# Two mixture layers of a two-layer decoder: gate and adapter columns ahead of the dense product, their parts made in the loops before, and weight parts of layer 1 made further ahead

## What was changed

The columns of a mixture's weights are divided otherwise: the 138 adapter and gate columns (`head`) come as the small load, and the 512 dense columns as the streamed batch. The high and low parts of the small weights are made within the loops of the layer before. TensorE does `head` of a tile, transposes the next tile and does the dense product while VectorE routes, tile by tile; the raised adapter output is accumulated in the dense product's own bank. The top-two comparison has one subtraction and one comparison with a floor in place of two comparisons, a product and a sum, and the shift by the maximum goes into the exponential. The parts of `a1_q0` are made in the loop of `x0`, those of `a1_q1` ahead of the loop of `a1`. In the loops of `a1` and `x1` the weight parts are asked for further ahead, and `f1`'s dense weights are split in the last step of `x1`'s loop.

```diff
-        return ["f0_w", "a1_k"] if u + 2 == X0_GROUPS else ["a1_v"]
+        return ["f0_w", "a1_k"] if u + 2 == X0_GROUPS else ["a1_v", "a1_q0"]
...
             w.split_high(act, names[-1], 3)
+            if u == X0_GROUPS - 4:
+                small.high(act, 0)
+                small.high(act, 1)
...
             w.split_low(pool, names[-1], 3)
+            if u in (X0_GROUPS - 4, X0_GROUPS - 3):
+                small.low(pool, u - X0_GROUPS + 4)
...
-FIRST = D - ER - GATE
-REST = D - FIRST
+HEAD = ER + GATE
...
+Parts = namedtuple("Parts", "gh gl uh ul high low made")
+def mixture_parts(stack, k, tag, inputs):
+    nc = k.nc
+    (graw, uraw, _, _, _), loaded = inputs
...
+    gh, gl, uh, ul = sb("gh", [P, KT, HEAD]), sb("gl", [P, KT, HEAD]), sb("uh", [P, D]), sb("ul", [P, D])
+    splits = ((graw, gh, gl), (uraw, uh, ul))
+    m = semaphores(k, tag + "p", "w_hi w_lo")
+    def high(act, i):
+        raw, rounded, _ = splits[i]
+        act.wait_ge(loaded, 64)
+        nc.scalar.activation(rounded[:], raw[:], ACT.Copy).then_inc(m.w_hi, 1)
+    def low(pool, i):
+        raw, rounded, rest = splits[i]
+        pool.wait_ge(m.w_hi, i + 1)
+        nc.gpsimd.tensor_tensor(rest[:], raw[:], f32(rounded[:]), ALU.subtract).then_inc(m.w_lo, 1)
+    return Parts(gh, gl, uh, ul, high, low, m.w_lo)
...
     def gpsimd(pool):
         norm.inverse_roots(pool)
-        for i, (raw, high, low) in enumerate(splits):
-            pool.wait_ge(m.w_hi, i + 1)
-            nc.gpsimd.tensor_tensor(low[:], raw[:], f32(high[:]), ALU.subtract).then_inc(m.w_lo, 1)
         pool.wait_ge(loaded, 64)
         for t in range(tiles):
             pool.wait_ge(norm.m.tr, t + 1)
             nc.gpsimd.tensor_tensor(rows[:, t], rows[:, t], bias[:], ALU.add).then_inc(m.bias_done, 1)
-        for name in beside[:1]:
-            w.split_low(pool, name, 3)
+    def exponentials(act, t):
+        act.wait_ge(m.nmax_done, t + 1)
+        nc.scalar.activation(e[:, t], logits(t), ACT.Exp, bias=nmax[:, t:t + 1]).then_inc(m.exp_done, 1)
+    def raised_high(act, t):
+        act.wait_ge(m.ht_ready, t + 1)
+        nc.scalar.activation(hth[:, t], HB[t][:, 0:P], ACT.Copy, scale=SCALING).then_inc(m.ht_hi, 1)
     def scalar(act):
+        norm.high(act, 0)
+        exponentials(act, 0)
+        if thresholded:
+            act.wait_ge(m.nthr_done, 1)
+            nc.scalar.activation(ez[:], GB[0][:, ER + NE:ER + NE + 1], ACT.Exp, bias=nthr[:],
+                                 scale=-1.0).then_inc(m.ez_done, 1)
+        if tiles > 1:
+            norm.high(act, 1)
+        if tiles > 1:
+            exponentials(act, 1)
         for t in range(tiles):
+            raised_high(act, t)
+        for name in beside:
             w.split_high(act, name, 3)
+    def largest(dve, t):
+        dve.wait_ge(m.head_ready, t + 1)
+        nc.vector.tensor_reduce(nmax[:, t:t + 1], logits(t), AX.X, ALU.max, negate=True).then_inc(m.nmax_done, 1)
+    def raised_low(dve, t):
+        dve.wait_ge(m.ht_hi, t + 1)
+        nc.vector.scalar_tensor_tensor(htl[:, t], HB[t][:, 0:P], SCALING, f32(hth[:, t]), ALU.mult,
+                                       ALU.subtract).then_inc(m.ht_lo, 1)
+    def top_two(dve, t):
+        LINKS = 6
+        at = t * LINKS
+        dve.wait_ge(m.exp_done, t + 1)
+        own = e[:, t].unsqueeze(2).to_broadcast([P, NE, NE])
+        other = e[:, t].unsqueeze(1).to_broadcast([P, NE, NE])
+        nc.vector.tensor_tensor(diff[:, t], other, own, ALU.subtract).then_inc(m.link, 1)
+        dve.wait_ge(m.link, at + 1)
+        nc.vector.tensor_tensor(more[:, t], diff[:, t], floor[:], ALU.is_gt).then_inc(m.link, 1)
+        dve.wait_ge(m.link, at + 2)
+        nc.vector.tensor_reduce(over[:, t], more[:, t], AX.X, ALU.add).then_inc(m.link, 1)
+        dve.wait_ge(m.link, at + 3)
+        nc.vector.scalar_tensor_tensor(rank[:, t], over[:, t], 1.5, e[:, t], ALU.is_lt, ALU.mult).then_inc(m.link, 1)
+        dve.wait_ge(m.link, at + 4)
+        nc.vector.tensor_reduce(total[:, t:t + 1], rank[:, t], AX.X, ALU.add).then_inc(m.link, 1)
+        dve.wait_ge(m.link, at + 5)
+        nc.vector.reciprocal(inv[:, t:t + 1], total[:, t:t + 1]).then_inc(m.link, 1)
+        dve.wait_ge(m.link, at + LINKS)
+    def over_threshold(dve):
...
+    def weighted(dve, t):
+        nc.vector.scalar_tensor_tensor(experts(hw[:, t]), experts(GB[t][:, 0:ER]), inv[:, t:t + 1],
+                                       rank[:, t].unsqueeze(2).to_broadcast([P, NE, RANK]), ALU.mult,
+                                       ALU.mult).then_inc(m.hw_done, 1)
+    def vector(dve):
         if thresholded:
+            dve.wait_ge(loaded, 64)
+            nc.vector.tensor_scalar(nthr[:], thr[:], -1.0, None, ALU.mult).then_inc(m.nthr_done, 1)
+            boundary(dve, before, norm)
             norm.low(dve, 0)
-        if thresholded:
-            dve.wait_ge(m.a_ready, 1)
-            logits = AB[0][:, ER:ER + GATE].unsqueeze(1)
+            largest(dve, 0)
+            over_threshold(dve)
+            weighted(dve, 0)
+            raised_low(dve, 0)
+            return
+        before.output(dve, 0)
+        norm.moments(dve, 0)
+        norm.normalise(dve, 0)
+        before.output(dve, 1)
+        norm.moments(dve, 1)
+        norm.low(dve, 0)
+        norm.normalise(dve, 1)
+        largest(dve, 0)
+        norm.low(dve, 1)
+        dve.wait_ge(loaded, 64)
+        top_two(dve, 0)
+        weighted(dve, 0)
+        largest(dve, 1)
+        raised_low(dve, 0)
+        top_two(dve, 1)
+        weighted(dve, 1)
+        raised_low(dve, 1)
+    def output(dve, t):
+        dve.wait_ge(m.bias_done, t + 1)
+        dve.wait_ge(m.y_ready, t + 1)
+        nc.vector.tensor_tensor(rows[:, t], YB[t][:], rows[:, t], ALU.add).then_inc(m.y_done, 1)
+    def tensor(pe):
+        def head(t, then=None):
+            return norm.products(pe, t, GB[t][:, 0:HEAD], [(gh[:, kt], gl[:, kt]) for kt in range(KT)], then)
+        def base(t):
+            tok = slice(t * P, (t + 1) * P)
+            products(nc, YB[t][:], [(k.xh[:, kt, tok], k.xl[:, kt, tok], *w.parts(weights, kt)) for kt in range(KT)],
+                     stop=False).then_inc(m.base_ready, 1)
+        def raise_weighted(t):
+            pe.wait_ge(m.hw_done, t + 1)
+            nc.tensor.transpose(HB[t][:, 0:P], hw[:, t], k.ident[:]).then_inc(m.ht_ready, 1)
+        def up(t):
+            pe.wait_ge(m.ht_lo, t + 1)
+            products(nc, YB[t][:], [(hth[:, t], htl[:, t], uh[:], ul[:])], start=False).then_inc(m.y_ready, 1)
+        norm.transpose(pe, 0)
+        pe.wait_ge(small.made, 2)
+        head(0).then_inc(m.head_ready, 1)
+        if tiles > 1:
+            norm.transpose(pe, 1)
+        w.wait(pe, weights)
+        base(0)
+        if tiles > 1:
+            head(1).then_inc(m.head_ready, 1)
+            raise_weighted(0)
+            base(1)
+            up(0)
+            raise_weighted(1)
+            up(1)
...
     def second_half(p):
-        return ahead[2 * p]
-    def first_half(p):
-        return ahead[2 * p - 1]
+        return ahead[2 * p + 1]
+    def next_half(p):
+        return ahead[2 * p + 2]
...
-        w.split_low(pool, "a1_q1", 3)
+        w.split_low(pool, *ahead[0])
         for p in range(STEPS):
-                w.split_low(pool, *second_half(p - 1))
+                w.split_low(pool, *next_half(p - 1))
...
-            if p:
-                w.split_low(pool, *first_half(p))
-        w.split_low(pool, *ahead[-1])
+            w.split_low(pool, *second_half(p))
...
+        w.split_high(act, *ahead[0])
...
+            if p < STEPS:
+                w.split_high(act, *second_half(p))
             if 1 <= p < STEPS + 1:
                 i = p - 1
-                w.split_high(act, *first_half(p))
...
-            if p < STEPS:
-                w.split_high(act, *second_half(p))
+            if p + 1 < STEPS:
+                w.split_high(act, *next_half(p))
...
-        return f"x1_o{p // 2}", p % 2 * 2 + 1
+        return (f"x1_o{p // 2}", p % 2 * 2 + 1) if p < STEPS else ("f1_w", KT - 1)
...
+        w.split_low(pool, *ahead(0))
-            if p:
-                w.split_low(pool, ahead(p - 1)[0], ahead(p - 1)[1] - 1)
+            if p + 1 < STEPS:
+                w.split_low(pool, ahead(p + 1)[0], ahead(p + 1)[1] - 1)
...
-            if p:
-                w.split_low(pool, *ahead(p - 1))
-        w.split_low(pool, *ahead(STEPS - 1))
-        w.split_low(pool, "f1_w", 3)
+            w.split_low(pool, *ahead(p + 1))
+            if p in (STEPS // 2, STEPS // 2 + 1):
+                small.low(pool, p - STEPS // 2)
...
+        w.split_high(act, *ahead(0))
...
             if p < STEPS:
-                w.split_high(act, *ahead(p))
-        w.split_high(act, "f1_w", 3)
+                w.split_high(act, *ahead(p + 1))
+            if p == STEPS // 2 - 1:
+                small.high(act, 0)
+                small.high(act, 1)
...
+                small = mixture_parts(early, k, "f0", f0_inputs)
...
```

(120 more changed lines are left out.)

10 lines of the change are left out of this document (3 added, 7 removed).

## The program it belongs to

```python
# L0 mixture (f0): top 2 of 8
result = x @ W_base.T + b_base
probs  = softmax(x @ W_gate.T)
top_p, top_i = top_k(probs, 2);  top_p /= sum(top_p)
h  = einsum('bnd,erd->bner', x, A)
hw = h * route_w[..., None]
out = result + einsum('bner,eor->bno', hw, B)

# L1 mixture (f1): all experts whose gate is over a threshold
gate = softmax(xf @ W_gate.T)
thr  = sigmoid(xf @ W_thr + b_thr) * 0.125
w = relu(gate - thr);  w /= sum(w) or 1
out = base + einsum('ner,ne,eor->no', h, w, B_w) * 2

x = layernorm(x + a0(x));  x = layernorm(x + x0(x, ctx));  x = layernorm(x + f0(x))
x = layernorm(x + a1(x));  x = layernorm(x + x1(x, ctx));  x = layernorm(x + f1(x))
```

## Where the time went without the edit

| | |
|---|---|
| time, median of 3 | 539.81 us (538.27 to 541.63) |
| the profiled execution | 540.63 us, span 538.8 us on the slowest core (534.3 to 538.8 over the cores) |
| granted TensorE clock, mean of a core | 0.937 to 0.957 |
| TensorE matmul busy | 474.8 us, 88% |
| VectorE / ScalarE / GpSimd busy | 278.4 / 290.0 / 315.8 us |
| chain that ended last | TensorE 69%, VectorE 11%, ScalarE 7%, GpSimd 6% |
| `f0`: first product to last output added | 216.9 to 239.0 us of the span |
| `f1`: first product to last output added | 522.3 to 534.0 us |

### Its profile

One profiled execution on the slowest core, in us unless ns is written; L12 is line 12 of the kernel. 1 busy time (PEld: TensorE's weight loads), 2 busy tenths in 40 slices (PEclk: granted clock), 3 DMA queues, 4 the chain that ended last, 5 costly groups with the idle time before them and its releaser, 6 DMA issues.

```text
span 538.8 us, 8486 instructions; the slowest of 8 cores (534.3 to 538.8 us)
## 1 busy us (share of the span) xinstructions
PE 474.8 (88%) x2982; PEld 395.9 (73%) x2982; DVE 278.4 (52%) x609; ACT 290.0 (54%) x793; POOL 315.8 (59%) x281
## 2 busy tenths in 40 slices
PE   2779996999999996749998999999878999999964
PEld 2657663767777764538997989998666999999843
DVE  1278726265555554672456655556545354444524
ACT  2588723465555561323585677775812476566630
POOL 1088945355555584632196968778831095765961
PEclk9599997999999987958998999999999999999976
DMA  7994114744444446000029234242440246441000
GB/s 196 334 223 141 33 69 126 265 158 161 154 156 154 162 150 234 0 0 1 2 74 317 92 145 149 86 158 85 150 156 1 76 160 235 157 165 71 2 0 19
DMA packets 12825, 67.60 MB, mean 125 GB/s; under 512 B 2672, under 2 KB 3184, under 8 KB 5232
## 3 DMA queue, kind: packets, MB, share of 16 engines
q1 hardware_dynamic: 12784, 67.06, 37.2%
HBM read 66.80 MB, written 0.26 MB: 124 GB/s over the span
## 4 chain that ended last, share of the span: by engine, by line
PE 69%; DVE 11%; ACT 7%; POOL 6%; issue 4%; DMA 2%; SPq 1%; POOLq 0%; ACTq 0%; DVEq 0%
PE bank L54 44%; PE bank L1739 5%; POOL w_low L164 4%; PE bank L805 2%; PE bank L797 2%; ACT w_high L150 2%; PE bank L1761 2%; DMA w_raw<-in_a_wq 2%; DVE a_ol L1417 1%; PE bank L239 1%; PE bank L833 1%; PE bank L625 1%; PE bank L258 1%; PE bank L264 1%; PE bank L610 1%
## 5 line engine op out<-in xcount | busy, mean ns | idle before, releaser
L164 POOL TENSOR_TENSOR w_low<-w_raw,w_high 128x512 fp32r<-128x512 f32 x159 | 203.5, 1302 | 51.4 <-ACT w_high L150 51.4
L150 ACT ACTIVATE w_high<-w_raw 128x512 fp32r<-128x512 f32 x152 | 87.1, 632 | 5.8 <-DMA w_raw<-in_a_wq 5.8
L54 PE MATMUL bank<-xT_high,w_high 128*128 128x256 f32 (+1 forms) x176 | 51.5, 293 | 4.9 <-DVE w_low L167 4.8
L1289 POOL TENSOR_TENSOR a_pb<-a_pb,a_rinv 128x512 f32<-128x512 f32 (+1 forms) x32 | 25.8, 828 | 43.9 <-DVE a_rinv L1404 43.8
L54 PE MATMUL bank<-xT_low,w_high 128*128 128x256 f32 (+1 forms) x176 | 50.8, 289 | 0.0
L54 PE MATMUL bank<-xT_high,w_low 128*128 128x256 f32 (+1 forms) x176 | 50.7, 288 | 0.0
L1593 POOL TENSOR_TENSOR x_pb<-x_pb,x_rinv 128x640 f32<-128x640 f32 x16 | 20.0, 1253 | 37.5 <-DVE x_rinv L1702 37.5
L1342 ACT ACTIVATE a_pb<-bank,a_nmax 128x256 f32<-128x256 f32 x64 | 26.4, 418 | 25.8 <-DVE a_nmax L1396 24.6
L54 PEld LDWEIGHTS bank<-xT_high,w_high 128*128 128x128 f32 x176 | 34.2, 194 | 6.0 <-DVE w_low L167 5.1
L54 PE MATMUL bank<-w_high,a_oh 128*128 128x512 f32 x72 | 30.5, 424 | 6.7 <-DVE a_ol L1418 5.9
L54 PEld LDWEIGHTS bank<-xT_low,w_high 128*128 128x128 f32 x176 | 34.3, 195 | 0.1
(11 more groups left out here) (280 smaller groups left out, 1359.3 us busy)
## 6 DMA issues: line engine op xcount, KB each, us to landing
w_raw<-in_x_wq SPq DMA_DIRECT2D x16, 1024.0 KB, 5.9
w_raw<-in_x_wo SPq DMA_DIRECT2D x16, 1024.0 KB, 5.5
w_raw<-in_a_wo SPq DMA_DIRECT2D x9, 1024.0 KB, 5.9
w_raw<-in_a_wq SPq DMA_DIRECT2D x8, 1024.0 KB, 6.1
w_raw<-in_x_wk SPq DMA_DIRECT2D x3, 1024.0 KB, 18.6
w_raw<-in_x_wv SPq DMA_DIRECT2D x3, 1024.0 KB, 5.2
w_raw<-in_f_w SPq DMA_DIRECT2D x2, 1024.0 KB, 5.3
w_raw<-in_a_wk SPq DMA_DIRECT2D x1, 1024.0 KB, 5.2
```

The costliest lines, as they stand in the source:

```text
L54: last = nc.tensor.matmul(out, lhsT, rhs, start=start and i == 0, stop=stop and i == len(passes) - 1, skip_group_check=cover)
L150: self.nc.scalar.activation(self.high[:, slot, c], raw, ACT.Copy).then_inc(self.m.high_act, 1)
L164: self.nc.gpsimd.tensor_tensor(self.low[:, slot, c], raw, f32(self.high[:, slot, c]), ALU.subtract).then_inc(self.m.low_pool, 1)
L1289: last = nc.gpsimd.tensor_tensor(pv, pv, rinv[:, p % 2, :, q:q + 1].to_broadcast([P, 2, S - q * P]), ALU.mult)
```

## Timing with the edit

Change in run time: +3.6%.

The changed kernel takes 559.3 us (median of 4 runs, 556.59 to 561.0), the kernel before 540.72 us beside it: ratio 1.0355, 95% interval 1.0289 to 1.042. It is slower by 3.5%, where 528.3 us was forecast.

What follows compares the result with a forecast made beforehand. The prediction took f0's end as set by one serial path, and the a1 and x1 loops as bound by TensorE. Its sum was 539.8 - 10.5 (f0) - 1.5 (f1) + 0.5 (queues) = 528.3 us, range 524.0 to 533.5.

Steps and rivals of the forecast that it cites:

- The loops of a1 and x1 are bound by TensorE; the same parts made earlier change little.: Loops of a1 and x1: little change expected; 0.5 us given back for work put into x0's and x1's in-order queues.
- The way to a slower kernel: a1's 16 steps: earlier splits make ScalarE wait for a split buffer, 1 us a step, 544 us; slower by over 1%: 0.03.
- f0: 8.2 us to the first output, 2.5 us behind it.: f0: hidden routing and a halved chain bring the first output 8.2 us earlier; full clock saves the projection behind about 2.5.
- f1: 1.3 us from the hidden routing, perhaps 1.8 with its weights split earlier.: f1: routing hides behind the dense product, removing 1.3 us of wait, perhaps 1.8 with earlier weight splits; 1.5 entered the sum.
- VectorE's operations are slow beside GpSimd's splits.: f0's routing: a 128-element comparison takes 1.35 us while GpSimd splits weights for 5.11 us; overlap taken as the cause.

## Afterwards

### Why the prediction was wrong

The main cause of the measured outcome is the order of two instructions in GpSimd's queue in x1's loop. The change has GpSimd split a chunk of the next weights ahead of scaling the probabilities of the step, and the high part of that chunk is made by ScalarE only at the end of the same step. The scaling starts 5.5 us after its input is ready, TensorE waits 17.1 us over 15 steps, a step in the middle of the loop lasts 6.90 us instead of 5.77, and the loop 96.9 us instead of 76.9. With the chunk taken behind the scaling and nothing else changed the kernel took 536.1 us instead of 559.3; with only this loop's new splitting put into the kernel before it took 561.1 us instead of 540.4.

- **"The loops of a1 and x1 are bound by TensorE; the same parts made earlier change little."** This is the step that failed. That TensorE had no wait there before was read rightly, but it was a statement on the old order of the queues. A queue that is idle 1.4 us a step ahead of the scaling has 1.4 us of slack and no more, and the change put a wait of 3.19 us ahead of it. The diff showed it: ScalarE splits `ahead(p + 1)` last in step p, and GpSimd asks for the same half batch ahead of the scaling of step p. The work was counted, the order was not followed. It cost 20.0 us in the loop and 2.0 us at its end on the slowest core; 0.5 us was set down for everything that was put into the queues of x0 and x1. The Trainium skill, "PSUM — Partial Sum Buffer", section "Engine vs sequencer instructions", says that the queues of ScalarE, VectorE and GpSimd are strictly first in, first out. The trace agrees: the scaling had its input at 461.42 us and started at 466.96, behind the split.
- **The way to a slower kernel.** Named was ScalarE waiting in a1 for a split buffer still in use, 544 us. It was another engine, loop and wait: the changed kernel has no wait of ScalarE for a split buffer in a1's loop. The distance ahead costs little in x1 once the scaling is first: the loop takes 78.2 us, for 77.2 with the splits as before, and the stretch behind it 10.8 us for 11.9.
- **f0: 8.2 us to the first output, 2.5 us behind it.** The mechanism holds: routing hidden, and 4.2 us less from norm to norm, 1.2 us less at a1's opening, 5.4 us of the 10.7 that the two terms make (10.5 went into the forecast's sum). The first output came 14.2 us after the first product, where 10.2 was reckoned and 18.35 was before. The term mis-sized most is the dense product of tile 0, reckoned at 0.23 us a product. The granted clock was 0.50 (1.2 GHz of 2.4) from 218 to 224 us, after TensorE had been busy 1.90 of 3.00 us (215 to 218), so it took 5.2 us for 2.8. Tile 1's transposes began 1.0 us later after the first product than reckoned, of which 0.9 us is the norm's scaling at 1.48 us beside GpSimd's bias add. Another 0.7 us is the output standing in VectorE's queue behind a small operation of tile 1. The saving of 2.5 us behind f0 was for a full clock, and the projection there still starts at the low one.
- **f1: 1.3 us from the hidden routing, perhaps 1.8 with its weights split earlier.** Right in size for the routing: f1 took 13.5 to 13.7 us on the cores for a median of 14.9, 1.3 us less, and the wait for the routed tile is gone. The size is not steady: with the scaling first the same f1 took 12.3 to 14.8 us, a median of 14.2. The saving from splitting f1's weights earlier, 1.1 us, shows only with the scaling first; in the change as made that stretch was 2.0 us longer on the slowest core.
- **VectorE's operations are slow beside GpSimd's splits.** Borne out in f0: comparisons fell from 1.35 us for 128 elements a row to 0.22 us for 64, and size alone does not explain it, since in the kernel before one operation on 16 elements a row took 0.80 us, ending as GpSimd's splits did (230.9 us), and its like at 231.36 us, on as many elements and with GpSimd idle, 0.18 us. It was not followed into a1. With a1's splits further ahead, a copy of two elements on VectorE took 7.34 us behind GpSimd's unbroken work where it had taken 4.94, and a1's loop grew from 119.2 to 123.6 us on the slowest core. From the kernel with the scaling first (536.1 us), putting a1's splits back took it to 532.4 us; leaving them and moving that copy to ScalarE took it to 527.3 us, 8.8 us less. The Trainium skill, "SBUF — State Buffer", section "Who interferes with whom", says that a VectorE copy or cast can contend with GpSimd for a shared pair of ports, and that whoever issues first has the pair for its whole instruction while the other is blocked. The trace agrees for most copies of the loop: beside GpSimd they took 0.2 to 1.3 us and ended 0.02 to 0.03 us after the end of the GpSimd instruction that they met. The long one is held past that: its 7.34 us span the end of one split, two scalings of a_pb and four more splits, at 0.8 to 1.3 us each.

With only the mixtures changed and both loops as before the kernel took 533.1 us (ratio 0.9884, 0.9838 to 0.9931). That is 7.3 us less than the 540.4 us beside it, where the forecast's terms for the two mixtures add up to 12.0 us: the right sign and three fifths of the size.

What stays open: why the clock was low in the dense product of f0's first tile was not tried (in the kernel before, TensorE was busy 1.73 of 3.00 us in the same place and the clock stayed 1.00), nor f0 with the bias added later. How the 8.8 us divide between TensorE's wait for the copy and the lower clock behind that wait was not separated. That a shared port holds the copy is the Trainium skill's mechanism; the runs show that copies beside GpSimd end with a GpSimd instruction and that the wait goes when the copy is moved. Why most are over at the first such end, and one at the loop's start only at the fourth, sixth or seventh, is not known.

### What to carry to other kernels

When a loop prepares work for later steps, write down for each queue, in order, what each instruction waits for and when in the step that is made; work ahead must stand behind the step's own work, unless its input is from the step before. "TensorE never waits here" says only how much slack the present order has, so look for the engine ahead of it whose start follows its input at once. And keep short VectorE copies off a chain that runs beside long GpSimd work: here ScalarE did the same copy with no such wait.

### What the runs showed of the hardware

- A VectorE copy of 128x2 elements takes 0.17 us alone. Beside GpSimd it took 0.2 to 1.3 us and ended 0.02 to 0.03 us after the first end of a GpSimd instruction; but one copy near the start of a1's loop was over only at the fourth such end in the kernel before (4.94 us), and at the sixth or seventh in the changed one (6.0 and 7.3 us), as GpSimd paused. A pause is not needed: with only x1's loop changed, one copy took 2.47 us and was over at the second such end, with GpSimd still at work. Neighbouring subtractions that read a bank, at 0.69 us for 128x510 and 128x512 elements, were not lengthened beside GpSimd (273.34 us with the copy moved, 272.20 in the changed kernel).
- The copies' cost did not show as TensorE's waits alone: on the slowest core 7.6 us of wait for a_ol with the scaling first in x1's loop, 2.0 us with the copy moved as well, and 8.8 us of time. Behind the longest wait the granted clock was 0.50 for 4 us (280 to 284 us of the changed kernel); with the copy moved it stayed 1.00 there.
- Two equal cores can fall into different rhythms of one loop: with the scaling first, a1's loop lasted 118.9 to 119.0, 121.3 or 123.6 us on the cores of the same execution with the copy on VectorE, and 115.8 us on all eight with it on ScalarE. Over all runs the loop's length goes with the longest copy: 115.4 to 115.5 us where that was 1.2 to 2.5 us, 116.8 to 120.2 at 4.9 us, 118.9 to 121.4 at 6.0 us, 123.6 to 124.5 at 7.3 us.
